# A random-feature attention and gated FFN layer on eight cores: x1 transposed by DMA, attention's norm over two token sets, an early silu table

### What is the reference?

```python
def rfs(xw, ab, AB, gs):                       # random features
    dot = einsum('...d,rd->...r', xw, ab[:, None] * gs)
    corr = (0.5 * sum(xw * xw, -1))[..., None] * (ab * ab)
    return 1 / sqrt(1024) * AB * exp(dot - corr)

def attn(x):                                   # x (2, 8192, 1024)
    weights = rfs(input_weights, xis, exp(xis), proj)   # (1024, 1024)
    feats = rfs(x, xis, exp(xis), proj)                 # (..., 1024)
    return einsum('bsr,or->bso', feats, weights)

def ffn(x):                                    # hidden size 3072, int8 weights / 127
    gate = x @ wg.T; up = x @ wu.T
    return (silu(gate) * up) @ wd.T

x = layernorm(x + attn(x))                     # this is x1
x = layernorm(x + ffn(x))
```

### Which lines change?

- x1 of a set is transposed by one DMA from `x1k` to `x1t`, issued by the sync engine behind the norm and ahead of the store of x1. TensorE's transposes, ScalarE's copies out of PSUM and the identity are gone.
- Attention's matmuls use four pairs of banks in turn. In VectorE's program the normed x1 of set i-1 comes after `z` and the small operations of set i; a block sum comes after that.
- The norm of the last set stays in the first unit of gate and up. Behind its root, ScalarE does a Silu of 8 elements a partition into a spare tile.

```diff
+    def dma_turn(self, eng, name, dst, src, *tokens):
+        return self.mark(eng, lambda e: e.dma_start_transpose(dst, src), *tokens, by=16, name=name)
...
-    def attn(i, between=None, later=None):
-        b0 = 2 * ((i + 2) % 3)
+    def attn(i):
+        b0 = 2 * (i % 4)
...
                 t_r[0], t_mm1, turned.get(i - 4), st_x1.get(i - 4))
+            turn(i)
             st_x1[i] = p.dma("sync", f"st_x1{i % 4}", x1_hbm[i * 128:(i + 1) * 128, :], x1k[:, o:o + 1024], ln1[i])
-        if later is not None:
-            later.extend([lambda: t_r.append(root()), apply])
-            return
-        t_r.append(root())
-        if between is not None:
-            between()
-        apply()
+        return lambda: t_r.append(root()), apply
...
-    def turn(i, b):
+    def turn(i):
         t, m = divmod(i, 4)
-        pt = bank(b).bitcast(BF16)
-        for dk in range(DK):
-            fn = lambda e, dk=dk: e.transpose(
-                pt[:, dk * 128:(dk + 1) * 128], x1k[...], ident[:, :])
...
+        o = (i % 4) * 1024
         dst = x1t[:, t * 4096:(t + 1) * 4096].rearrange("p (dk n) -> p dk n", dk=DK)[:, :, m * 128:(m + 1) * 128]
-        src = pt.rearrange("p (dk n) -> p dk n", dk=DK)
-        t_x1t[i] = freed[b] = p.mark("scalar", lambda e: e.activation(dst, src, AF.Copy), tok, t_mm1)
+        t_x1t[i] = turned[i] = p.dma_turn("sync", f"turn{i % 4}", dst, x1k[:, o:o + 1024], ln1[i], t_mm1)
...
     for i in range(NM):
-        attn(i, x_sum_next if 10 <= i < 15 else None, last_norm if i == NM - 1 else None)
-        if i >= 2:
-            turn(i - 2, 6 + i % 2)
+        step = attn(i)
+        if i > 0:
+            last_norm[1]()
+        if i < NM - 1:
+            step[0]()
+        if 10 <= i < 15:
+            x_sum_next()
+        last_norm = step
...
+    def silu_table():
+        p.run("scalar", lambda e: e.activation(spare[:, :], xisc[:, :], AF.Silu), t_xis)
...
         if u == 0:
             root, apply = last_norm
-            gate_up(u, n, pr, 0, root, lambda: (apply(), turn(NM - 2, 6)))
+            gate_up(u, n, pr, 0, lambda: (root(), silu_table()), apply)
...
-            gate_up(u, n, pr, 1, None, lambda: turn(NM - 1, 3))
```

More of the change, by code:

```diff
@@ L100, in at @@
         return nc.alloc_sbuf_tensor_at(name, [128, cols], dt, offset=SBUF0 + int(kb * KB))
-    ident = at("ident", 0, 128, BF16)
-    identsrc = at("identsrc", 0.25, 128, BF16)
     mhalf = at("mhalf", 0.5, 128, BF16)
@@ L108, in build_nc @@
     lnst2 = at("lnst2", 1.375, 8 * 16, F32)
+    spare = at("spare", 1.875, DK, F32)
     proj = at("proj", 2, 8192, BF16)
@@ L147, in build_nc @@
     t_xis = p.dma("sync", "ld_xis", xisc[:, :], xisc_h[:, :])
-    t_src = p.mark("vector", lambda e: e.memset(identsrc[:, :], 1.0))
     t_half = p.mark("vector", lambda e: e.memset(mhalf[:, :], -0.5))
@@ L168, in build_nc @@
         load_pj(0, k)
-    t_ident = p.mark("gpsimd", lambda e: e.affine_select(
-        ident[:, :], identsrc[:, :], [[-1, 128]], OP.is_equal, 0.0, base=0, channel_multiplier=1), t_src)
     for k in range(4):
@@ L532, in build_nc @@
     x_halves = {}
-    last_norm = []
     x_todo = [5, 3, 4, 6, 2]
@@ L635, in build_nc @@
             x_half(1, 1, (3, 4))
+        gate_up(u, n, pr, 1)
         if u == 0:
-            gate_up(u, n, pr, 1, None, lambda: turn(NM - 1, 3))
             x_half(1, 0, (4, 2))
             x_half(1, 1, (5,))
-        else:
-            gate_up(u, n, pr, 1)
         if u == 1:
```

### Where does the old version spend its time?

How to read it: one execution, slowest core, us unless ns; L and a number is a source line. 1 busy time by engine, 2 the same in 40 slices (tenths; PEclk the granted TensorE clock), 3 DMA queues, 4 the chain that set the end, 5 groups by cost and what they waited for, 6 DMA issues and landing times.

```text
span 626.6 us, 9345 instructions; the slowest of 8 cores (623.0 to 626.6 us)
## 1 busy us (share of the span) xinstructions
PE 598.2 (95%) x2832; PEld 271.9 (43%) x2832; DVE 432.5 (69%) x689; ACT 196.9 (31%) x368; POOL 370.9 (59%) x337
## 2 busy tenths in 40 slices
PE   3799999999998999999999999999999999999995
PEld 1244444455543444444444444444444444444442
DVE  1275923466889887777777778777777859785775
ACT  0244424456672222322322332232230014400243
POOL 9201999400001156999999999999813596523950
PEclk9999999999998999999999999999999999999998
DMA  8999361555410011133234224133431929883433
GB/s 100 161 168 256 113 219 41 192 196 189 165 51 0 2 67 69 35 127 135 72 114 161 75 86 159 49 112 134 159 138 48 319 104 310 314 283 114 189 134 135
DMA packets 28209, 86.07 MB, mean 137 GB/s; under 512 B 2432, under 2 KB 9600, under 8 KB 24832
## 3 DMA queue, kind: packets, MB, share of 16 engines
q1 hardware_dynamic: 19568, 54.27, 25.0%
q0 software_dynamic: 8448, 30.94, 19.1%
q10 hardware_dynamic: 144, 0.26, 0.1%
HBM read 60.82 MB, written 23.59 MB: 135 GB/s over the span
## 4 chain that ended last, share of the span: by engine, by line
PE 79%; DVE 6%; issue 4%; ACT 4%; DMA 4%; POOL 1%; DVEq 0%; ACTq 0%; POOLq 0%
PE P L560 44%; PE P L851 23%; PE P L295 6%; PE P L327 4%; DMA xf<-xfm 4%; DVE z L460 3%; ACT junk L430 2%; PE P L259 1%; ACT lnst L431 1%; POOL xf L80 1%; POOL proj L80 1%; PE P L360 1%; PE P L442 1%; DVE xsum L186 1%; ACT lnst L433 0%
## 5 line engine op out<-in xcount | busy, mean ns | idle before, releaser
L560 PE MATMUL P<-x1t,ring 128*128 128x512 bf16 x768 | 182.9, 380 | 4.5 <-DVE ebuf L579 3.0
L186 POOL TENSOR_TENSOR ring<-ring 128x512 bf16<-128x512 bf16 x120 | 135.2, 1160 | 13.3 <-DMA ring<-wgu 9.5
L560 PE MATMUL P<-xsum,ring 128*128 128x512 bf16 x576 | 141.0, 381 | 0.3 <-DVE xsum L186 0.3
L560 PEld LDWEIGHTS P<-x1t,ring 128*128 128x128 bf16 x768 | 74.9, 98 | 96.3 <-issue 7.8
L621 POOL TENSOR_TENSOR hact<-wbuf,hact 128x512 bf16<-128x512 f32 x24 | 27.8, 1160 | 124.7 <-ACT ebuf L575 76.4
L186 POOL TENSOR_TENSOR stage<-stage 128x512 bf16<-128x512 bf16 x60 | 70.8, 1215 | 43.8 <-DMA stage<-wd 41.9
L560 PEld LDWEIGHTS P<-xsum,ring 128*128 128x128 bf16 x576 | 56.5, 98 | 69.1 <-issue 2.5
L851 PE MATMUL P<-tbuf,hact 128*128 128x512 bf16 x384 | 83.7, 379 | 0.0
L295 PE MATMUL P<-xf,proj 128*128 128x512 bf16 x256 | 60.1, 394 | 14.5 <-DMA proj<-projT 13.1
L851 PE MATMUL P<-tbuf,sbuf 128*128 128x512 bf16 x288 | 62.8, 379 | 0.0
L575 ACT ACTIVATE ebuf<-P 128x512 f32<-128x512 f32 x48 | 28.2, 588 | 102.1 <-PE P L560 102.1
(11 more groups left out here) (83 smaller groups left out, 668.3 us busy)
## 6 DMA issues: line engine op xcount, KB each, us to landing
tbuf<-t_hbm SPq DMA_DIRECT2D x14, 1536.0 KB, 7.8
ring<-wgu POOLq DMA_DIRECT2D x12, 1024.0 KB, 5.3
xtok_sb<-xtok SPq DMA_DIRECT2D x16, 512.0 KB, 3.6
t_hbm<-stage SPq DMA_DIRECT2D x8, 896.0 KB, 5.0
stage<-wd POOLq DMA_DIRECT2D x12, 512.0 KB, 3.7
xf<-xfm POOLq DMA_DIRECT2D x16, 256.0 KB, 25.7
x_hbm<-x1k SPq DMA_DIRECT2D x16, 256.0 KB, 2.0
xres<-x_hbm SPq DMA_DIRECT2D x16, 256.0 KB, 6.6
```

What stands on the lines that cost most here:

```text
L186: out[o] = (p.mark(eng, lambda e: e.tensor_tensor(d, a, b, op), *toks, *behind),)
L560: fn = lambda e, dk=dk, lhsT=lhsT, rhs=rhs: e.matmul(bank(b), lhsT, rhs, start=(start and dk == 0), stop=(stop and dk == 3), skip_group_ch ...
```

### How fast was the old version?

| | before |
|---|---|
| time, median of 3 runs | 631.14 us (630.51 to 631.99) |
| the profiled execution's own time | 628.51 us |
| its span, slowest of 8 cores | 626.6 us (others from 623.0) |
| TensorE busy | 598.2 us, 95% of the span |
| VectorE busy | 432.5 us, 69% |
| ScalarE busy | 196.9 us, 31% |
| GpSimd busy | 370.9 us, 59% |
| attention, 114 to 175 us: TensorE, VectorE, ScalarE busy | 60.72, 40.68, 36.66 us |
| handover to gate and up, 175 to 213 us: TensorE, VectorE, ScalarE busy | 33.20, 32.96, 16.15 us |

### Faster or slower?

New time over old: 0.9876, so faster.

The change made the kernel faster: 622.92 us (median of 4 runs, 621.98 to 623.50) against 630.83 us (4 runs, 629.87 to 631.99), a ratio of 0.9876 with a 95% interval of 0.9858 to 0.9895, or 7.9 us.

The account below looks back on a forecast made before the run. Attention was taken to be paced by two nearly equal loops, TensorE's 3.90 us and VectorE's 4.05 us a set; 6.0 + 0.5 - 1.0 = 5.5 us gained gave 625.6 us, range 621.5 to 635 us.

Parts of the forecast that it names:

- both loops: Attention: TensorE takes 3.90 us a set, VectorE 4.05 us; the change takes 0.45 us from TensorE and the root wait from VectorE.
- VectorE ending last: End of attention: TensorE runs ahead into the fourth pair of banks, then waits in the handover for VectorE; no separate size.
- Ten sets without a block sum at TensorE's pace: First ten sets of attention: VectorE needs about 2.9 us, below 3.45 us of matmuls; gain 10 x 0.60 = 6.0 us.
- Nothing won in the sets with a block sum: Five attention sets with a block sum: VectorE needs some 4.1 us, as long as before, so no gain.
- The bank pairs: Attention's sets with block sums: TensorE runs ahead into the fourth pair of banks, then waits for VectorE; no gain priced.
- The early table load: Handover to gate and up: the 1.28 us load is hidden, but VectorE's queue hides most of that gain; 0.5 us won.
- 1 us lost for transposes that land late: Attention's block sums: the last transposes land late before sums that need them; 1 us set against the gain.
- The price of the transposing DMA: Attention's sixteen DMA transposes: up to about 3.4 us each they keep pace, and four slots hide their latency.
- The way to slower: Attention: transposes run serially at 5 us, slots fill, 80 us replace about 61; time near 648 us; chance of slower 0.24.

### Why was the prediction right, and where its terms were off?

The main cause of the outcome is that two loops of attention were shortened together. Before, a set of 128 tokens cost TensorE 3.90 us (3.45 of matmuls, 0.45 of transposes) and VectorE 4.05 us, because the normed x1 waited for the root of its own set (13.3 us of waiting in 15 sets). With the DMA transposes and the norm over two sets, z (VectorE's first operation of a set) follows z at 3.46 us in the sets without a block sum, which VectorE forms in each of five sets from the eleventh on, and the last z starts 58.01 us after attention's first matmul instead of 64.75: 6.7 of the 7.3 us that the stages show, of 7.9 us in the medians.

Either alone does much less. With VectorE's old order, and the DMA transposes kept, the last z came after 65.24 us, no sooner than before; with TensorE's transposes and the three bank pairs put back, and the new norm kept, after 62.20 us. The first took 627.6 us and the second 626.3 us, where the kernel before took 629.9 us on the same chip; the whole change took 622.9 us against 630.8 us.

The prediction had this mechanism: both loops, the ten sets that gain and VectorE ending last. Its sum, 5.5 us, fell short of the 7.3 us of the stages by 1.8 us: 1.0 for a loss that did not come, 0.6 for the sets with a block sum, 0.45 for the first set's wait, less 0.3 in the ten sets. The measured time lies 1.4 us from the lower end of the forecast range, 621.5 to 635 us.

Point by point:

- **Ten sets without a block sum at TensorE's pace, 6.0 us.** Right. From the first z to the eleventh it took 40.27 us before and 34.53 us after, 5.7 us less. VectorE's work a set, put at 2.9 us, came out too: it waits 0.53 of 3.46 us.
- **Nothing won in the sets with a block sum.** Nearly right. From the eleventh z to the last it took 20.27 us before and 19.71 us after: 0.6 us less. VectorE's work a set, put at 4.1 us, is 3.94 us there.
- **The bank pairs.** The prediction gave the fourth pair only the role of letting TensorE run ahead. It also spares the first set its wait of 0.7 us for a bank; with three pairs put back, the last z came 0.45 us later. This term was missing.
- **The early table load, 0.5 us, most of it hidden by VectorE's queue.** The size came out (the first Silu starts 0.47 us sooner after the last z), but by luck: the reason was wrong. With the load put back alone, the first Silu started 1.29 us later and down 1.3 us later on like cores, the whole 1.28 us of the load. The rest was taken back elsewhere: behind the last z, VectorE now first writes the normed x1 of the set before it, 0.81 us, which was done earlier in the old order. On the load, the Trainium skill ("ScalarE: Activation LUTs", What ACT_TABLE_LOAD costs) gives about 1.28 us for the load and about 1.38 us for a drain; the trace agrees with the load (1.28 us) and shows no such drain: with the load put back the Silu began 0.02 us behind it, and in the changed kernel the load itself began 0.02 us behind the root's last operation (176.24 + 0.20 us to 176.46).
- **1 us lost for transposes that land late, ahead of block sums.** This step failed. Block sums waited 0.0 us for them; a transpose lands in 3.1 to 5.4 us, and the sets' slots and the order of the sums leave more time than that. Without this term and with the first set's, the sum would have come to about 7 us.
- **The price of the transposing DMA: at "up to about 3.4 us each" it would keep pace.** The condition, set beside the 2.0 us in which a plain store lands, was put on the wrong quantity. Landing took 4.4 us, more than a set, and cost nothing, because one is issued every 3.46 us and so the next is under way before one has landed; what has to stay below a set's 3.46 us is the pitch at which the queue gets through a set's DMAs.
- **The way to slower: 5 us each, 80 us of attention, 648 us.** The queue can be that slow, but the price was too high. With every transpose issued twice that pitch was 5.1 us a set and the first block sum waited 8.8 us, but the last z came after 69.0 us and the kernel took 633.5 us: slower than before, yet far from 648, because z kept 3.45 us for eight sets before the queue's lag reached it.

The Trainium skill ("VectorE: DVE Perf Modes", Rules for kernel authors) advises TensorE for a 128x128 transpose where PSUM will do, and the DMA otherwise. Here the measurement decides the other way: one set's transposes took 0.45 us of TensorE and over 4 us by DMA, and the DMA still won once VectorE's wait was gone as well (622.9 us, against 626.3 us with TensorE's transposes put back), because TensorE was on the pacing loop and the DMA was not.

What stays open: the medians differ by 7.9 us and the stages by 7.3 us; the two executions that the stages come from differ by 5.8 us, and in them attention began 0.9 us later after the change. The rest is within the scatter of the time at which attention begins (110 to 115 us over the cores), and no run isolates it.

### What carries over to other kernels?

When two engines pace a stage with loops of nearly equal length, price each loop by itself, from one start to the next start of the same instruction; shortening one is worth only the difference to the other, and the gain of a combined change cannot be split between its parts. An engine that is allowed to run ahead into spare buffers looks faster in its stage and gives the lead back where it next depends on the slower one, so measure at the last instruction of the slower engine. Work that is moved to DMA should be judged by the pitch of the queue against the loop, with the latency charged only to a consumer that comes that soon.

### What did the hardware show unexpectedly?

In the handover to gate and up TensorE's granted clock fell on six of the eight cores of the changed kernel and not on two, with the same program and the same waits ahead. In the kernel before it fell on six as well, so it is no part of the gain. Windows view of core 1, then of core 0 at the same place of its program (columns as above):

```profile
190.00:193.00 3.00, 0.94 (x6) 0.32 (x4) 2.89 (x4) 0.60 (x1) 0.45 (x1) 1.00 0.00 0
193.00:196.00 3.00, 3.00 (x9) 1.14 (x8) 2.69 (x5) 1.12 (x2) 0.00 (x0) 0.51 0.00 0
```

```profile
186.40:189.40 3.00, 0.94 (x6) 0.32 (x4) 2.87 (x4) 0.60 (x1) 0.43 (x1) 1.00 0.00 0
189.40:192.40 3.00, 3.00 (x16) 1.37 (x15) 2.71 (x5) 1.14 (x2) 0.00 (x0) 1.00 0.01 3
```

On core 1 the clock stood at 0.51 (the level of 1.2 GHz) behind a stretch in which TensorE was busy for 0.94 of 3 us; on core 0, behind the same 0.94 us and the same wait of 2.06 us, it stayed at 1.00 (2.4 GHz). The six cores took 295.2 to 295.3 us from the last z to down, the two 294.0 and 294.1: an episode costs 1.2 us. With TensorE's transposes put back no core had one (294.0 to 294.2 us), so part of what that kernel kept came from the clock. With VectorE's old order all eight cores had one, of 7 to 10 us, that shows no price behind the last z: from there to down it took 293.5 us, the least of all.

The DMA share of attention went to 0.98 with one transpose a set, and the plain DMAs beside it became slower to land (the store 3.8 instead of 2.0 us, the loads of x 5.1 instead of 3.4 us), though the bytes moved rose only from 175 to 237 GB/s. The share is no measure of the room that is left: from 115 to 170 us it reads 1.01.
